# Three transposes of a graph network by block swaps between SBUF tiles, and three sums on GpSimd

## What was changed

xh0, xh3 and x3 are copied by 16 DMAs each from one SBUF tile to another, with the 32 x 32 blocks swapped; one VectorE transpose makes h0t, ht and (without a copy, from ot) xt. The last sum is made in this layout, and four DMAs store it with the blocks swapped back. ReLU moves into the making of xh0 and xh3. x1, x2 and the last sum go from VectorE to GpSimd. The order of the instructions on every engine is new, and the loop runs five steps longer.

```diff
-    out_g = out.rearrange("(s g) n f -> s n g f", g=G)
+    out_s = out.rearrange("(s g) (b j) (c i) -> s c j (g b) i", g=G, j=BLOCK, i=BLOCK)
...
+            def swap_blocks(dst, src, sem):
+
                 for b in range(BLOCKS):
+                    for c in range(BLOCKS):
+                        sp.dma_start(dst[c * BLOCK:(c + 1) * BLOCK, :, b * BLOCK:(b + 1) * BLOCK],
+                                     src[b * BLOCK:(b + 1) * BLOCK, :, c * BLOCK:(c + 1) * BLOCK]).then_inc(sem, 16)
...
+                if on[-1]:
+                    sp.wait_ge(S["xh3_done"], k - 1)
+                    wait(sp, S["ht_done"], k - 3)
+                    sp.sem_inc(S["tick"], 1)
+                    swap_blocks(h3b[:, p], xh3[:, p], h3b_loaded[p])
...
+                if on[3]:
+                    wait(sp, S["x1_done"], k + 1)
+                    wait(sp, S["x1_done"], k + 1)
+                    sp.sem_inc(S["tick"], 1)
+                    sp.dma_start(x_in[:, p], x_g[k + 2]).then_inc(x_loaded[p], 16)
+                if on[-2]:
+                    sp.wait_ge(S["x3_done"], k - 2)
+                    wait(sp, S["x4_done"], k - 6)
+                    sp.sem_inc(S["tick"], 1)
+                    swap_blocks(x3b[:, (s + 1) % 4], x3[:, (s + 1) % 4], x3b_loaded[(s + 1) % 4])
+                if on[4]:
+                    wait(sp, S["deg_done"], k + 2)
+                    sp.sem_inc(S["tick"], 1)
+                    sp.dma_start(adj_in[:, q], adj_g[k + 3]).then_inc(adj_loaded[q], 16)
+                if on[2]:
+                    sp.wait_ge(S["xh0_done"], k + 2)
+                    wait(sp, S["h0t_done"], k)
+                    sp.sem_inc(S["tick"], 1)
+                    swap_blocks(h0b[:, q], xh0[:, q], h0b_loaded[q])
+                if on[-5]:
+                    sp.wait_ge(S["x4_done"], k - 5)
+                    sp.sem_inc(S["tick"], 1)
+                    for c in range(BLOCKS):
+                        sp.dma_start(out_s[k - 6][c], x4[c * BLOCK:(c + 1) * BLOCK, p].rearrange("p g (b i) -> p (g b) i", i=BLOCK)).then_inc(x_stored[p], 16)
...
+                    nc.gpsimd.tensor_tensor(x4[:, p], xt[:], x3b[:, s], ALU.add).then_inc(S["x4_done"], 1)
...
+                    nc.gpsimd.tensor_tensor(x2[:], x1[:], sp[:], ALU.add).then_inc(S["x2_done"], 1)
...
+                    nc.gpsimd.tensor_tensor(x1[:], x_in[:, p], u0[:], ALU.add).then_inc(S["x1_done"], 1)
...
-                    act.wait_ge(S["ht_psum"], k + 1)
-                    wait(act, S["hd_done"], k - 1)
-                    nc.scalar.activation(ht[:, p], XA[:], ACT.Relu).then_inc(S["ht_done"], 1)
-                    act.wait_ge(S["ht_psum"], k + 1)
-                    nc.scalar.activation(ht_hi[:, p], XA[:], ACT.Relu).then_inc(S["ht_hi_done"], 1)
...
-                    act.wait_ge(S["h0t_psum"], k + 3)
-                    nc.scalar.activation(h0t[:], XA[:], ACT.Relu).then_inc(S["h0t_done"], 1)
...
+                    nc.vector.transpose(h0t[:], h0b[:, q]).then_inc(S["h0t_done"], 1)
...
+                    nc.vector.transpose(ht[:, q], h3b[:, q]).then_inc(S["ht_done"], 1)
...
+                    nc.vector.transpose(xt[:], ot[:]).then_inc(S["xt_done"], 1)
...
-                    transposes(XA, xh3).then_inc(S["ht_psum"], 1)
...
-                    transposes(XB, ot).then_inc(S["ot_psum"], 1)
...
-                    transposes(XA, xh0).then_inc(S["h0t_psum"], 1)
```

More of the change, by code:

```diff
@@ L2 @@
 from concourse import mybir
+import math
 from contextlib import ExitStack
@@ L168, in graph_net @@
         nm3 = sb("nm3", [P, G])
-        xh3 = sb("xh3", [P, G, P])
+        x3b = sb("x3b", [P, 4, G, P])
+        xh3 = sb("xh3", [P, 2, G, P])
+        h3b = sb("h3b", [P, 2, G, P])
         ht = sb("ht", [P, 2, G, P])
@@ L198, in graph_net @@
         xc_lo = sb("xc_lo", [P, G, P], f32r)
+        with nc.sbuf_tensor("w_raw", [P, N_SPLIT, P], f32) as w_raw:
+            pass
         ge = sb("ge", [P, 2, GP])
@@ L280, in graph_net, with wait @@
         x_stored = (S["x_stored_0"], S["x_stored_1"])
-        def wait(eng, sem, n):
+        h3b_loaded = S["h3b_loaded_0"], S["h3b_loaded_1"]
+        h0b_loaded = S["h0b_loaded_0"], S["h0b_loaded_1"]
+        x3b_loaded = [S[f"x3b_loaded_{i}"] for i in range(4)]
+        def wait(eng, sem, n, each=1):
             if n > 0:
-                eng.wait_ge(sem, min(n, NG))
+                eng.wait_ge(sem, each * min(n, NG))
         def steps(eng, body):
             def peeled(k):
-                body(k, k // 2, k % 4, {ahead: 1 <= k + ahead <= NG for ahead in range(-3, 6)})
-            for k in range(-4, NG + 4):
+                body(k, k // 2, k % 4, {ahead: 1 <= k + ahead <= NG for ahead in range(-8, 6)})
+            for k in range(-4, NG + 9):
                 peeled(k)
@@ new lines, in body @@
+                if on[-5]:
[3 more added lines that the diff above has]
+                        sp.dma_start(out_s[k - 6][c], x4[c * BLOCK:(c + 1) * BLOCK, p].rearrange("p g (b i) -> p (g b) i", i=BLOCK)).then_inc(x_stored[p], 16)
+                if on[3]:
+                    wait(sp, S["adj_t_done"], k + 1)
+                    sp.sem_inc(S["tick"], 1)
+                    for b in range(BLOCKS):
+                        sp.dma_start(adj_b[b * BLOCK:(b + 1) * BLOCK, p].rearrange("p g (c i) -> p (g c) i", i=BLOCK),
+                                     adj_s[k + 2][b]).then_inc(adj_b_loaded[p], 16)
@@ L381, in body @@
                 p, q = s % 2, (s + 1) % 2
+                if on[1]:
+                    if k < 2:
+                        wait(pool, S["loads_consts"], N_CONSTS * 16)
+                    pool.wait_ge(S["x2_done"], k + 1)
+                    nc.gpsimd.tensor_tensor(x2b[:], x2[:], b2_bc[:].unsqueeze(1).broadcast_to([P, G, P]),
+                                            ALU.add).then_inc(S["x2b_done"], 1)
+                if on[2]:
+                    pool.wait_ge(S["pin1_done"], k + 2)
+                    nc.gpsimd.tensor_tensor(q1[:], pin1[:], neg_half[:, 0:G], ALU.pow).then_inc(S["q1_done"], 1)
+                    pool.wait_ge(S["cin_done"], k + 2)
+                    nc.gpsimd.tensor_tensor(crs[:, q], cin[:], neg_half[:, 0:8], ALU.pow).then_inc(S["crs_done"], 1)
+                if on[-3]:
+                    pool.wait_ge(x3b_loaded[s], ((k - 4) // 4 + 1) * 16 * BLOCKS * BLOCKS)
+                    pool.wait_ge(S["xt_done"], k - 3)
+                    if u - 2 > 0:
+                        pool.wait_ge(x_stored[p], (u - 2) * 16 * BLOCKS)
+                    nc.gpsimd.tensor_tensor(x4[:, p], xt[:], x3b[:, s], ALU.add).then_inc(S["x4_done"], 1)
+                if on[0]:
+                    pool.wait_ge(S["peb_done"], k)
+                    nc.gpsimd.tensor_tensor(ho[:], parity(ht[:, q], 1), pe_sb[:, 1], ALU.add).then_inc(S["ho_done"], 1)
+                    pool.wait_ge(S["pea_done"], k)
+                    nc.gpsimd.tensor_tensor(he[:], parity(ht[:, q], 0), pe_sb[:, 0], ALU.add).then_inc(S["he_done"], 1)
+                if on[1]:
+                    pool.wait_ge(S["pin3_done"], k + 1)
+                    nc.gpsimd.tensor_tensor(rs3[:], pin3[:], neg_half[:, 0:G], ALU.pow).then_inc(S["rs3_done"], 1)
                 if on[4]:
@@ L467, in body @@
                     nc.scalar.activation(xc_hi[:], cv[:], ACT.Relu).then_inc(S["xc_hi_done"], 1)
+                if on[1]:
+                    act.wait_ge(S["ht_done"], k + 1)
+                    nc.scalar.activation(ht_hi[:, p], ht[:, p], ACT.Copy).then_inc(S["ht_hi_done"], 1)
                 if on[3]:
-                    act.wait_ge(S["h0t_psum"], k + 3)
-                    nc.scalar.activation(h0t[:], XA[:], ACT.Relu).then_inc(S["h0t_done"], 1)
+                    act.wait_ge(S["t0_done"], k + 3)
+                    for g in range(G):
+                        last = nc.scalar.activation(u0[:, g], t0[:, g], ACT.Relu, scale=dm[:, g:g + 1])
+                    last.then_inc(S["u0_done"], 1)
+                if on[0]:
+                    if k < 2:
+                        act.wait_ge(S["weights_split"], 2)
+                        act.wait_ge(S["consts_ready"], 5)
+                    act.wait_ge(S["gr_done"], k)
+                    nc.scalar.activation(ge[:, 0], flat(GR), ACT.Exp, bias=gb[:, 0:1], scale=-1.0).then_inc(S["ge_done"], 1)
                 if on[1]:
                     if k < 2:
-                        act.wait_ge(S["bn_shift"], 1)
+                        act.wait_ge(S["bn_scale"], 3)
                         act.wait_ge(S["pads_set"], 6)
@@ L501, in body @@
                 if on[4]:
-                    if k < 2:
-                        act.wait_ge(S["loads_first"], N_FIRST * 16)
-                    act.wait_ge(S["rsd_done"], k + 4)
-                    wait(act, S["y0_done"], k + 3)
-                    for g in range(G):
-                        last = nc.scalar.activation(bb[:, g], b0_bc[:], ACT.Copy, scale=rsd[:, g:g + 1])
-                    last.then_inc(S["bb_done"], 1)
```

(220 more changed lines are left out.)

497 lines of the change are left out of this document (132 added, 365 removed).

## The program it belongs to

```python
h = jnp.maximum(_layernorm(x, axis=-1), 0.0)
x = x + _L0_gnn_ref(h, adj, nodemask, W, b)          # relu(mask * A_norm @ (h @ W.T + b))
h = jnp.maximum(_layernorm(x, axis=-1), 0.0)
x = x + _L1_gnn_ref(h, adj, gamma, beta, ...)        # softplus(xn @ W_self + L @ xn @ W_neigh)
h = jnp.maximum(_layernorm(x, axis=-1), 0.0)
x = x + _L2_gnn_ref(h, adj, weight, bias)            # A_norm @ (h @ W) + b
h = jnp.maximum(_layernorm(x, axis=-1), 0.0)
x = x + _L3_gnn_ref(h, ...)                          # two convolutions, exp(-distance) messages, GRU gate
...
    h = relu(_bn(_conv1d(xc, conv1_w, 0), ...))      # xc is x transposed
    h = _bn(_conv1d(h, conv2_w, 8), ...)
    x_conv = transpose(relu(h + xc))
...
    return (1.0 - z) * nn_ + z * x
```

## Baseline

| what | value |
| --- | --- |
| median of 3 runs | 941.41 us (940.98 to 942.34) |
| the profiled execution's own time | 943.33 us |
| its span | 939.8 us |
| granted TensorE clock, mean | 0.982 |
| TensorE (PE) busy | 880.6 us, 94% |
| VectorE (DVE) busy | 848.5 us, 90% |
| ScalarE (ACT) busy | 801.4 us, 85% |
| GpSimd (POOL) busy | 351.3 us, 37% |
| DMA packets, share of 16 engines | 120,864, 16.2% |
| chain that ended last | PE 90%, DVE 4%, ACT 3% |

### Its profile

One profiled execution on the slowest core, in us unless ns is written; L12 is line 12 of the kernel. 1 busy time (PEld: TensorE's weight loads), 2 busy tenths in 40 slices (PEclk: granted clock), 3 DMA queues, 4 the chain that ended last, 5 costly groups with the idle time before them and its releaser, 6 DMA issues.

```text
span 939.8 us, 19550 instructions
## 1 busy us (share of the span) xinstructions
PE 880.6 (94%) x6368; PEld 825.1 (88%) x6368; DVE 848.5 (90%) x3282; ACT 801.4 (85%) x1794; POOL 351.3 (37%) x302
## 2 busy tenths in 40 slices
PE   2349999999999999999999999999999999999995
PEld 1348999999999999999999999999999999999984
DVE  4588999999999999999999999999999999999754
ACT  3547999999999999999998999999999999998863
POOL 3233443443434334334443444434434334342210
PEclk9959999999999999999999999999999999999997
DMA  6111111011112110211111011111110111200000
GB/s 168 34 34 35 35 47 46 16 43 45 36 46 47 46 42 17 46 35 46 46 46 46 30 29 46 35 46 46 46 47 14 44 44 37 47 12 13 12 12 23
DMA packets 120966, 37.19 MB, mean 40 GB/s; under 512 B 70048, under 2 KB 120608, under 8 KB 120736
## 3 DMA queue, kind: packets, MB, share of 16 engines
q1 hardware_dynamic: 120864, 35.94, 16.2%
HBM read 27.54 MB, written 8.39 MB: 38 GB/s over the span
## 4 chain that ended last, share of the span: by engine, by line
PE 90%; DVE 4%; ACT 3%; SPq 1%; issue 1%; DMA 1%; POOL 0%; DVEq 0%; ACTq 0%
PE bank_conv L862 12%; PE bank_conv L863 11%; PE bank_conv L864 11%; PE bank_c L855 9%; PE bank_a L855 6%; PE bank_a L849 5%; PE bank_hn L855 3%; PE bank_rb L964 3%; PE bank_in L855 3%; PE bank_rb L855 3%; PE bank_z L862 2%; PE bank_rb L863 2%; PE bank_z L864 2%; PE bank_rb L864 2%; PE bank_rb L862 2%; PE bank_z L863 2%
## 5 line engine op out<-in xcount | busy, mean ns | idle before, releaser
L862 PE MATMUL bank_conv<-c_hi,w_hi 128*128 128x264 f32 (+1 forms) x544 | 161.1, 296 | 1.2 <-DVE c_lo L661 1.2
L863 PE MATMUL bank_conv<-c_lo,w_hi 128*128 128x264 f32 (+1 forms) x544 | 156.1, 287 | 0.0
L864 PE MATMUL bank_conv<-c_hi,w_lo 128*128 128x264 f32 (+1 forms) x544 | 155.8, 286 | 0.0
L862 PEld LDWEIGHTS bank_conv<-c_hi,w_hi 128*128 128x128 f32 x544 | 102.6, 189 | 4.3 <-DVE c_lo L661 1.6
L863 PEld LDWEIGHTS bank_conv<-c_lo,w_hi 128*128 128x128 f32 x544 | 102.4, 188 | 4.2
L385 POOL TENSOR_TENSOR rsd<-pind,neg_half 128x8 f32<-128x8 f32 x32 | 52.4, 1636 | 140.1 <-DVE pind L834 140.1
L864 PEld LDWEIGHTS bank_conv<-c_hi,w_lo 128*128 128x128 f32 x544 | 102.6, 189 | 0.0
L862 PE MATMUL bank_conv<-cs_hi,w_hi 128*128 128x256 f32 x288 | 84.8, 295 | 0.0
L602 DVE BATCH_NORM_STATS2 st<-x 128x6 f32<-128x128 f32 x384 | 83.5, 281 | 1.2
L863 PE MATMUL bank_conv<-cs_lo,w_hi 128*128 128x256 f32 x288 | 82.4, 286 | 0.0
L864 PE MATMUL bank_conv<-cs_hi,w_lo 128*128 128x256 f32 x288 | 82.3, 286 | 0.0
(11 more groups left out here) (209 smaller groups left out, 3078.7 us busy)
## 6 DMA issues: line engine op xcount, KB each, us to landing
x_in<-in_x SPq DMA_DIRECT2D x32, 256.0 KB, 2.9
adj_in<-in_adj SPq DMA_DIRECT2D x32, 256.0 KB, 3.5
adj_b<-in_adj SPq DMA_DIRECT2D x128, 64.0 KB, 3.3
out<-x SPq DMA_DIRECT2D x32, 256.0 KB, 2.3
w_raw<-in_conv_t SPq DMA_DIRECT2D x1, 1088.0 KB, 5.5
w_raw<-in_ih_t SPq DMA_DIRECT2D x1, 384.0 KB, 5.2
w_raw<-in_hh_t SPq DMA_DIRECT2D x1, 192.0 KB, 4.9
b_bc<-in_rows SPq DMA_DIRECT2D x2, 64.0 KB, 3.4
```

What stands on the lines that cost most here:

```text
L862: nc.tensor.matmul(dst, w_hi[:, w], hi, start=start, stop=False)
L863: nc.tensor.matmul(dst, w_hi[:, w], lo, start=False, stop=False)
L864: return nc.tensor.matmul(dst, w_lo[:, w], hi, start=False, stop=stop)
```

## Forecast, written ahead of the run

SyncE's queue was taken to bound: 48 x 0.475 + 8 x 0.53 + about 1.2 = 28.2 us a set; 32 x 28.2 + 98 for filling and draining = 1000 us, 925 to 1060 in 8 of 10 cases.

## Measured

Change in run time: +54.1%.

The kernel became slower: 1452.01 us (1450.13 to 1453.83, 4 runs) against 941.88 us (4 runs), a ratio of 1.541 with a 95% interval of 1.538 to 1.543.

A forecast was written before the change was run, and what follows sets the result against it.

The forecast's parts named there:

- the queue becomes the bound, above VectorE: SyncE's queue: 58 issues instead of 7 make 28.2 us a set, above 27.03 now and above VectorE.
- 0.475 us for each of the 48 swap issues: SyncE's queue: each issue of the three swaps priced like constant loads, 48 x 0.475 us a set.
- The rest of the issues and the gaps: SyncE's queue, besides the swaps: 8 x 0.53 us plus about 1.2 us for two whole loads and the waits.
- the queue runs without a pause once it is the bound: SyncE's queue: only about 1.2 us a set allowed for the two whole loads and the waits together.
- The 3 us of flight after a swap: Each set's own path: two swaps, each some 8 us of issue and 3 us of flight.
- VectorE evens out: VectorE loses x1, x2 and the last sum, about 0.69 us each, gains three 0.70 us transposes: still 26.1 us.
- by the compute engines alone a set takes 26.1 to 26.4 us: Compute engines without the queue: 26.1 to 26.4 us a set, some 25 us less over 32 sets.
- longer filling and draining (98 us instead of 76): Both ends of the kernel: two swaps in each set's path lengthen them from about 76 us to about 98.
- the other side that was named: SyncE: an SBUF-to-SBUF issue under 0.43 us, kernel about 925 us; faster by over 0.2% given 0.22.
- 25.2 us a set: TensorE: twelve transposes a set leave, 0.15 us each, 1.8 us less, so it would allow 25.2 us.
- the one evacuation that was counted: ScalarE: the change was to take one evacuation off it; no time was given.

## Review

### Why the direction was right and the size was wrong

**The main cause** is SyncE's queue. The change puts 58 DMA issues a set on it instead of 7, and they go out one after the other: 38.3 us a set, and 5.4 us more in which the queue waits for the blocks that it sent last. That makes 43.8 us a set against 27.03. With the same bytes in the same pieces sent by 22 issues a set instead of 58 (the blocks are then copied without being swapped) the kernel took 946.3 us instead of 1452; and with 48 idle issues a set and nothing else of the change the kernel before went from 941 to 1215 us. Both say that the issues make the loss, not the transfers, not the transposes on VectorE and not the sums on GpSimd. The new order of the instructions costs nothing by itself either (it is in the 946.3 us); it costs time only where the queue is full, through the pause below.

**Forecast: the queue becomes the bound, above VectorE.** Right; the kernel was forecast slower for this reason.

**Forecast: 0.475 us for each of the 48 swap issues.** Wrong, and this is the first term that was mis-sized. That price was read from loads that come from HBM. The swaps have both ends in SBUF and took, in the set timed, 10.25 to 10.6 us for sixteen, 31.1 us a set where 48 x 0.475 = 22.8 had been counted (31.8 us in the mean of the steady stretch). In five series at rest an issue cost 0.63 to 0.65 us between two SBUF tiles and 0.47 from HBM. The swaps so cost 8.3 us a set more than counted. The rest of the issues and the gaps came to 38.3 - 31.1 = 7.2 us where 5.4 had been counted: 1.8 more.

The Trainium skill, "Perfetto Trace Analysis", section "DMA Instruction — HWDGE (DVE, Sync)", says that the sequencer is free for the next instruction only when all descriptors are generated and the excess increments are made, and that the profiler shows this stretch and not the movement of data. The trace agrees: the rows of the queue follow each other without overlap while the DMA engines are busy for 24%. The Trainium skill, "DMA: Bandwidth & Descriptors", section "Anatomy of one DMA — SWDGE (gpsimd) path", puts the dispatch of a DMA at about 50 ns, apart from making its descriptors, for a DMA issued from GpSimd. That is only a part of what the rows here hold, 0.47 and 0.64 us from issue to issue on SyncE, and for this queue the measurement decides.

**Forecast: the queue runs without a pause once it is the bound.** Wrong, and this is the wait that the sum left out: it had about 1.2 us for the two whole loads and all waits together. In each set the load of x_in waits for x1. The last steps of layer 0 are t0 on VectorE, u0 on ScalarE and x1 on GpSimd, and they need nothing of ht, the transposed input of the last layer. But they came behind work that waited for the swap issued last: VectorE stood at ht and had t0 behind it, ScalarE stood at ht_hi (the high part of ht) and had u0 behind it. From the last issue of the swap, its landing and ht, t0, u0 and x1 take 5.4 us, and the queue has nothing it may send meanwhile, since it takes its issues in order. With t0 moved ahead of ht alone the kernel took 1447 us, as ScalarE's arm remained; with u0 moved ahead of ht_hi as well it took 1319 us and the pause was gone (1.6 us in 800 us instead of 100.4). So 133 us of the loss come from this loop, in which the queue waits for work that waits for the queue. It costs time only where the queue is already full: with 22 issues a set and the unchanged order the kernel ran at 946 us.

The three terms give 8.3 + 1.8 + 5.4 = 15.5 us a set, and 28.2 + 15.5 = 43.7 stands against 43.8 measured. Over 32 sets that is some 496 us more than forecast; against it, filling and draining took 1452 - 32 x 43.8 = 50 us in this count and not 98, since the first and last steps hold fewer issues. The 3 us of flight after a swap in that forecast were too long as well: a swap's DMA landed 1.8 us after its issue.

**Forecast: VectorE evens out, and by the compute engines alone a set takes 26.1 to 26.4 us, with longer filling and draining (98 us instead of 76).** Nearly right. With 22 issues a set instead of 58 a set took 26.65 us, (802.18 - 322.56) / 18 by its loads, and 946.3 - 32 x 26.65 = 93.5 us went into both ends. So the other side that was named, about 925 us if issues were cheap, would not have come about either: the pace gained 0.4 us a set, 12 us in all, and the longer pipeline took 17 back. TensorE was busy for 395.50 of 400 us there, VectorE for 383.10; why TensorE did not get down to 25.2 us a set, as forecast, stays open. ScalarE lost two instructions a set (1794 became 1730 over 32 sets), and not the one evacuation that was counted, which changes nothing in the sum.

TensorE's granted clock fell from 1.00 in the steady stretch to 0.83. After the pause of 5 us its matmuls of 512 columns took 0.63 us instead of 0.39, at a granted clock of 0.50 (738 to 741 us), the lower of the two levels (1.2 and 2.4 GHz). That follows from the pauses: with fewer issues and the same instructions the clock was back at 1.00. It did not set the pace: none of the work between the swap of xh3 and the load of x_in is TensorE's, and with t0 and u0 moved ahead the queue hardly waited at a clock of 0.87. What it adds in the first and last steps was not separated.

### What to carry to other kernels

A DMA is paid for twice: by the engines that move it, and by the queue that issues it. Before work is moved off an engine by DMAs, multiply their number in a step of the pipeline by the time from one issue to the next, read from issues between the same kinds of memory, and hold that against the pace. And where one queue serves all stages in order, look whether anything it waits for stands, on any engine, behind work that waits for what the queue sent last; if so, the latency is added to every step, and every arm of that loop must be opened before the time moves.

### What the runs showed of the hardware

With the other engines at rest an issue between two SBUF tiles held SyncE's queue for 0.63 to 0.65 us and one from HBM for 0.47 us. The number of pieces and rows made no difference to the first: 128 pieces in 32 rows took 0.65 us, 32 pieces in 32 rows 0.63, 128 pieces in 128 rows 0.64, and in a running kernel copies of 512 pieces took 0.65 us each (four in 2.61 us). An engine that only fills a queue can so bound a kernel in which no compute engine is above 69% and the DMA engines are at 24%.
